# Orders of their own for five more iterations of a hand-ordered transformer-block kernel

## The chip, the cores and the metric

The kernel runs on one core of a Trainium2 chip. The metric is the device time of one launch in microseconds, the median of several runs. TensorE (PE) multiplies, VectorE (DVE), ScalarE (ACT) and GpSimd (POOL) work on what it leaves, SyncE (SP) issues most of the DMAs.

## The reference, cut

Two layers over 64 batches of 256 rows by 256 columns, each of a gated cross-attention (16 heads, 120 context rows) and a gated mixture of eight experts. In the first mixture every expert sees every row; in the last the router picks two of eight for each of the first 512 rows (two batches).

```
x = x + jnp.tanh(g_xattn[0]) * _L0_xattn_ref(_layernorm(x), ctx_1024, ...)
x = x + jnp.tanh(g_ffn[0])   * _L0_ffn_ref(_layernorm(x), ...)
x = x + jnp.tanh(g_xattn[1]) * _L1_xattn_ref(_layernorm(x), ctx_1024, ctx_1024, ...)
x = x + jnp.tanh(g_ffn[1])   * _L1_ffn_ref(_layernorm(x), ...)
```

The last line acts on the first two batches' 512 rows alone, the routed ones; the others pass.

## The kernel before, in words

Each batch goes through six groups of steps, named by a letter. `n` loads it and makes the queries, keys and values of the first attention (`n_load`, `n_stat`, `n_norm`, `n_tr`, `n_ctx`, `n_k`, `n_q`, `n_v`, `n_max`, `n_maxt`, `n_res`); `x` is that attention (`x_st` scores and exponentials, `x_pv` the weighted values, `x_mul` their scaling on VectorE, `x_hi` the split into two parts on ScalarE and GpSimd, `x_out`); `p` norms and gates for the experts; `y` is the eight experts (`y_ffn`) and the second attention (`y_k`, `y_v`, `y_tr3`, `y_q`, `y_max`, `y_maxt`, `y_st`, `y_pv`, `y_mul`, `y_hi`); `z` ends it (`z_hi`, `z_out`). `m` is the routed mixture over batches 0 and 1 once all batches are in: `m_gu` 0 to 15 (two for each expert), `m_sig`, `m_dn` 0 to 7, and the loads `m_weights` and `m_dnw`.

In one iteration of the loop five batches are in work: `n` of batch i + 1, `x` and `p` of i, `y` of i - 1, `z` of i - 2. There are 67 iterations: -1 to 2 written out, 3 to 62 in a hardware loop, 63, 64 and 65 written out (`run` and `one`). The order of the steps is a hand-written table, `ORDER`. Each engine walks that same list and takes the steps that it has a function for, so the table sets every engine's own queue; engines wait for each other by semaphores. An iteration at an end leaves out the steps that have no batch. Iterations 63, 64 and 65, in which `m` runs beside the rest, have tables of their own in `TAIL`.

The matmuls of most steps write one of four PSUM banks, the ring (`g`), chosen by the job's place in `ORDER`; `m` jobs get the bank that was used longest ago. A step that fills a bank waits until the fill before it in that bank has been emptied by ScalarE or VectorE (`to_fill`). The weights' split into a high and a low part (`split`, lines 610 and 1127, five pieces) hangs on steps of the first two iterations: its fourth and fifth pieces, the two halves of the expert weights `ew`, come after `x_pv` 1 and `x_pv` 2 of iteration 0. Both go through one staging buffer, and the fifth is loaded once the fourth is split (`STAGE_FREE`).

Of the kernel before, what the change touches and what calls it, by code (L numbers as in the profile page):

```python
# [62 lines left out]
TAIL = {
    B - 1: (
        ("m_load", 0), ("x_st", 0), ("y_k", 0), ("y_ffn", 0), ("z_hi", 1), ("y_ffn", 1), ("y_ffn", 2), ("y_ffn", 3),
        ("y_ffn", 4), ("z_out", 0), ("y_ffn", 5), ("y_ffn", 6), ("y_ffn", 7), ("x_st", 1), ("x_pv", 0), ("x_pv", 1),
        ("m_stat", 0), ("y_stat3", 0), ("x_mul", 0), ("x_hi", 0), ("x_st", 2), ("y_v", 0), ("y_norm3", 0), ("x_mul", 1),
        ("y_tr3", 0), ("y_res", 0), ("x_st", 3), ("x_pv", 2), ("m_norm", 0), ("m_coef", 0), ("m_coef", 1), ("x_hi", 1),
        ("x_mul", 2), ("x_pv", 3), ("m_zero", 0), ("m_dnb", 0), ("m_tr", 0), ("m_coef", 2), ("m_coef", 3), ("x_mul", 3),
        ("x_hi", 2), ("y_q", 0), ("x_hi", 3), ("x_out", 0), ("y_max", 0), ("x_out", 1), ("m_tr", 1), ("x_out", 2),  # L70
        ("m_ct", 0), ("y_max", 1), ("x_out", 3), ("m_bias", 0), ("m_gu", 0), ("p_stat", 0), ("p_norm", 0), ("y_maxt", 0),
        ("y_maxt", 1), ("p_tr2", 0), ("m_gu", 1), ("p_gate", 0), ("y_st", 0), ("p_lg", 0), ("p_load", 0), ("y_st", 1),
        ("y_pv", 0), ("y_mul", 0), ("p_wt", 0), ("y_pv", 1), ("p_eb", 0), ("y_mul", 1), ("p_ctx", 0), ("y_hi", 0),
        ("m_sig", 0), ("m_sig", 1),
    ),
    B: (
        ("y_k", 0), ("y_ffn", 0), ("z_hi", 1), ("y_ffn", 1), ("y_ffn", 2), ("y_ffn", 3), ("y_ffn", 4), ("z_out", 0),
        ("y_ffn", 5), ("y_ffn", 6), ("y_ffn", 7), ("m_gu", 2), ("y_stat3", 0), ("y_v", 0), ("m_dnw", 0), ("m_dnw", 1),
        ("y_norm3", 0), ("y_tr3", 0), ("m_sig", 2), ("m_gu", 3), ("y_res", 0), ("y_q", 0), ("m_dn", 0), ("m_weights", 2),
        ("m_sig", 3), ("y_max", 0), ("m_gu", 4), ("y_max", 1), ("m_sig", 4), ("m_dn", 1), ("m_weights", 3), ("y_maxt", 0),  # L80
        ("y_maxt", 1), ("m_gu", 5), ("m_sig", 5), ("y_st", 0), ("m_gu", 6), ("y_st", 1), ("m_gu", 7), ("y_pv", 0),
        ("y_mul", 0), ("y_pv", 1), ("m_dn", 2), ("m_weights", 4), ("m_sig", 6), ("m_sig", 7), ("y_mul", 1), ("y_hi", 0),
    ),
    B + 1: (
        ("m_gu", 8), ("z_hi", 1), ("z_out", 0), ("m_dn", 3), ("m_weights", 5), ("m_sig", 8), ("m_gu", 9), ("m_sig", 9),
        ("m_gu", 10), ("m_dn", 4), ("m_weights", 6), ("m_sig", 10), ("m_gu", 11), ("m_sig", 11), ("m_gu", 12), ("m_dn", 5),
        ("m_weights", 7), ("m_sig", 12), ("m_gu", 13), ("m_sig", 13), ("m_gu", 14), ("m_dn", 6), ("m_sig", 14), ("m_gu", 15),
        ("m_sig", 15), ("m_dn", 7), ("m_out", 0), ("m_out", 1),
    ),
}  # L90
# [57 lines left out]
class Signal:  # L150
# [1293 lines left out]
```

How the kernel before makes its waits and increments, by code:

```python
    def wait(self, eng, i, k):  # L156
        value = i * self.per + k
        if isinstance(value, int) and value <= 0:
            return
        eng.wait_ge(self.sem, value)
# [19 lines left out]
    def reached(self, eng, sems, job, value):  # L181
        if not isinstance(value, int) or value > 0:
            eng.wait_ge(sems[BANK[job]], value)
# [238 lines left out]
        @block.sync  # L422
# [1 line left out]
            def load_split(n):  # L424
                if n >= 2:
                    sp.wait_ge(split_lo, STAGE_FREE[n])
                if n == 1:
                    for row, a, block in wo_blocks:
                        blocks = staged(n).rearrange("p (k n) -> p k n", n=D)[row:row + 32, a::2, :]
                        sp.dma_start(blocks, block).then_inc(stage_in[STAGES[n]], 16)
                else:
                    sp.dma_start(staged(n), splits[n][0]).then_inc(stage_in[STAGES[n]], 16)
# [4 lines left out]
            for dst, src in ((tg, gates), (bo_tg, bo), (bo1_tg, bo1)):  # L437
                sp.dma_start(dst[:], src.partition_broadcast(P)).then_inc(small_in, 16)
            for dst, src in ((gate_b_s, gate_b), (bqkv1_s[:], bqkv1), (rw_s, router_w), (idx_s, router_idx), (gu_b_s, gu_b)):
                sp.dma_start(dst[:], src).then_inc(small_in, 16)
            load_split(1)
            sp.wait_ge(const_done, EB_ZEROED)
            for r in EB_ROWS:
                sp.dma_start(eb_s[r:r + NE, :], eb).then_inc(eb_in, 16)
# [99 lines left out]
            def y_k(i, _):  # L544
                if first(i):
                    pool.wait_ge(masks_done, 1)
                ring.empty(pool, i, Y_K)
```

## Time and profile before

| | us |
|---|---|
| median of 3 runs | 3806.58 |
| lowest, highest | 3801.39, 3808.2 |
| the profiled execution, its own time | 3805.2 |
| its span in the trace | 3803.1 |
| TensorE busy in the span | 3720.8 |
| VectorE, ScalarE, GpSimd busy | 2654.5, 1751.8, 1382.1 |

Busy time of TensorE counts work at the granted clock: at the lower level the same matmul is busy for longer. A wait is listed with the instruction that ended it.

### The profile page before, as it was taken

Reading aid. Unit: us, or ns where it says so; the run is one execution under the profiler, and the core shown is the slowest. Engines: PE = TensorE matmul, PEld = TensorE weight load, DVE = VectorE, ACT = ScalarE, POOL = GpSimd, SP = SyncE. Lnnn points to the kernel's source line nnn. Section 1 sums busy time; section 2 is a strip of 40 time slices with the busy share of each in tenths; the row PEclk is TensorE's granted clock in tenths of the full one; section 3 lists DMA queues with packets and bytes.
Section 4 is the critical chain, followed back from the end, with each engine's and each line's share of the span. In section 5 each row is a group of like instructions: output and inputs, shape, how many; then the busy total and the mean of one; then the engine's idle time right before and its main releaser. Section 6 shows DMA issues by size and latency. Waiting matters only on the chain.

```text
span 3803.1 us, 96516 instructions
## 1 busy us (share of the span) xinstructions
PE 3720.8 (98%) x34836; PEld 2975.4 (78%) x34836; DVE 2654.5 (70%) x5694; ACT 1751.8 (46%) x3371; POOL 1382.1 (36%) x1333
## 2 busy tenths in 40 slices
PE   6999999999999999999999999999999999999988
PEld 5788878878878878878878887887887887887854
DVE  4676776777777677677677677677677767767754
ACT  4445445445444444444444544544544444444421
POOL 3334333333333333433433433333333333343323
PEclk8999999999999999999999999999999999999989
DMA  2000000000000000000000000000000000000001
GB/s 91 14 17 9 15 16 9 15 16 13 11 16 13 11 16 13 11 16 14 12 15 16 9 15 16 9 15 16 9 15 16 13 11 16 13 11 16 26 19 53
DMA packets 58915, 64.81 MB, mean 17 GB/s; under 512 B 5344, under 2 KB 55808, under 8 KB 58240
## 3 DMA queue, kind: packets, MB, share of 16 engines
q10 hardware_dynamic: 34688, 32.52, 2.8%
q1 hardware_dynamic: 24192, 31.81, 2.5%
q8 instruction: 24, 0.39, 0.0%
q14 instruction: 11, 0.09, 0.0%
HBM read 47.01 MB, written 17.30 MB: 17 GB/s over the span
## 4 chain that ended last, share of the span: by engine, by line
PE 84%; DVE 10%; issue 2%; POOL 2%; DVEq 1%; ACT 0%; POOLq 0%; ACTq 0%
PE g L795 25%; PE g L801 15%; PE scores L795 10%; PE scores L897 6%; PE g L955 6%; DVE xn L1153 4%; PE g L864 4%; PE g L964 3%; PE scores L948 3%; PE scores L929 3%; DVE y_nm L1231 3%; PE g L815 3%; PE scores L901 2%; PE g L875 1%; POOL y_rstd L517 1%
## 5 line engine op out<-in xcount | busy, mean ns | idle before, releaser
L734 ACT ACTIVATE prob<-scores 120x1024 f32<-120x1024 f32 x512 | 510.2, 1022 | 498.5 <-PE scores L901 324.3
L1292 DVE SCALAR_TENSOR_TENSOR x<-g,lg_w,x 128x256 f32<-128x256 f32 x1024 | 483.2, 482 | 61.4 <-PE g L795 35.2
L570 POOL TENSOR_TENSOR q_lo<-an,q_hi 128x512 fp32r<-128x512 f32 x256 | 330.1, 1290 | 350.0 <-ACT q_hi L767 350.0
L636 ACT CAST q_hi<-g 128x512 fp32r<-128x512 f32 x256 | 150.0, 586 | 583.9 <-PE g L795 583.8
L795 PE MATMUL g<-ew_hi,yT_hi 128*128 128x512 f32 x1024 | 412.3, 403 | 0.0
L515 POOL TENSOR_TENSOR y_rstd<-y_mv,eps 128x2 f32<-128x2 f32 x128 | 25.0, 195 | 1049.2 <-DVE y_mv L1148 1049.2
L795 PE MATMUL g<-ew_lo,yT_hi 128*128 128x512 f32 x1024 | 401.7, 392 | 0.0
L795 PE MATMUL g<-ew_hi,yT_lo 128*128 128x512 f32 x1024 | 400.1, 391 | 0.0
L1231 DVE TENSOR_REDUCE x_nm<-g 128x4 f32<-128x480 f32 x512 | 310.4, 648 | 102.6 <-PE g L864 102.6
L1231 DVE TENSOR_REDUCE y_nm<-g 128x4 f32<-128x480 f32 x512 | 300.8, 650 | 112.0 <-PE g L875 111.9
L565 POOL TENSOR_TENSOR q_lo<-q_full,q_hi 128x512 fp32r<-128x512 f32 x256 | 328.6, 1304 | 37.9 <-ACT q_full L668 37.9
L549 POOL TENSOR_TENSOR kbd_hi<-k_hi,own_row 128x480 fp32r<-128x480 f32 x64 | 63.2, 987 | 754.4 <-DVE k_lo L1217 754.4
L1196 DVE TENSOR_TENSOR an<-g,inv 128x512 f32<-128x512 f32 x256 | 176.3, 689 | 226.9 <-ACT inv L757 148.2
L795 PE MATMUL scores<-wo_hi,q_hi 128*128 128x256 f32 x1024 | 307.2, 300 | 0.5 <-POOL q_lo L570 0.5
L795 PE MATMUL g<-xT_hi,wq_hi 128*128 128x256 f32 x1024 | 293.2, 286 | 0.3 <-DVE wq_lo L1127 0.3
L795 PE MATMUL scores<-wo_lo,q_hi 128*128 128x256 f32 x1024 | 287.7, 281 | 0.0
L795 PE MATMUL scores<-wo_hi,q_lo 128*128 128x256 f32 x1024 | 287.5, 281 | 0.0
L795 PE MATMUL g<-xT_hi,wq_lo 128*128 128x256 f32 x1024 | 286.9, 280 | 0.0
L795 PE MATMUL g<-xT_lo,wq_hi 128*128 128x256 f32 x1024 | 286.0, 279 | 0.0
L636 ACT CAST xT_hi<-g 128x512 fp32r<-128x512 f32 x64 | 37.6, 587 | 531.7 <-PE g L815 531.7
L955 PE MATMUL g<-prob,vx 120*32 120x256 f32 x4096 | 268.9, 380 | 0.0
L1153 DVE TENSOR_SCALAR xn<-x,y_mv,y_rstd 128x256 f32<-128x256 f32 x256 | 215.8, 883 | 72.0 <-POOL y_rstd L517 72.0
(213 smaller groups left out, 9904.8 us busy)
## 6 DMA issues: line engine op xcount, KB each, us to landing
x_in<-in_x ACTq DMA_DIRECT2D x64, 256.0 KB, 2.9
out<-y_x SPq DMA_DIRECT2D x64, 256.0 KB, 2.1
ctx_in<-in_ctx ACTq DMA_DIRECT2D x128, 120.0 KB, 2.4
wk_s<-in_gu SPq DMA_DIRECT2D x8, 512.0 KB, 3.7
vx<-in_ew SPq DMA_DIRECT2D x2, 1024.0 KB, 5.1
wk_s<-in_wk SPq DMA_DIRECT2D x1, 1024.0 KB, 5.4
prob<-in_wq SPq DMA_DIRECT2D x1, 1024.0 KB, 7.9
wv_s<-in_wv SPq DMA_DIRECT2D x1, 1024.0 KB, 10.6
```

The lines of the kernel that those rows point to most:

```text
L565: g.tensor_tensor(flat(q[1][:, 2 * c:2 * c + 2, :]), q_full[:, c % 2, :], flat(q[0][:, 2 * c:2 * c + 2, :]).bitcast(F32), ALU.subtract).th ...
L570: g.tensor_tensor(q[1][:, 2 * h:2 * h + 2, :], an[:, 2 * (h % 2):2 * (h % 2) + 2, :], q[0][:, 2 * h:2 * h + 2, :].bitcast(F32), ALU.subtra ...
L636: a.copy(dst, ring.bank(job)[:, 0:cols]).then_inc(done.sem, 1)
L734: a.activation(prob[:, e % 2].rearrange("p o u s -> p (o u s)"), scores[0:NK, banks, :].rearrange("p o c -> p (o c)"), ACT.Exp, scale=scal ...
L795: ins = t_.matmul(out_, lhsT[u], rhs[v], start=first and n == 1, stop=last and n == 3 * len(terms))
L801: ins = t_.matmul(out_, lhsT, rhs, start=n == 0, stop=n == len(terms) - 1)
L897: t_.matmul(scores[0:NK, o, cols], keys(rows, p)[a], queries(rows, p)[b], start=a + b == 0, stop=False)
L955: ins = t_.matmul(ring.bank(X_PV[g])[32 * j:32 * j + 32, a * S:(a + 1) * S], vx[0:NK, col:col + 32], prob[:, g % 2, j % 2, j // 2, :], sta ...
L1153: ins = v.tensor_scalar(dst[:, t, :], src[:, t, :], mv[:, t, 0:1], rs[:, 1, t:t + 1], ALU.subtract, ALU.mult)
L1196: ring.has_emptied(v.tensor_tensor(an[:, 2 * (g % 2):2 * (g % 2) + 2, :], ring.bank(X_PV[g])[:].rearrange("p (a s) -> p a s", a=2), inv[:, ...
L1231: ring.has_emptied(v.tensor_reduce(heads, ring.bank(job[1])[:, 0:4 * NK].rearrange("p (h n) -> p h n", h=4), AX_X, ALU.max, negate=True), ...
L1292: ins = v.scalar_tensor_tensor(out=x1[:, t, :], in0=ring.bank(Y_FFN[j])[:, o * D:(o + 1) * D], scalar=lg_w[:, t, 2 * n + o:2 * n + o + 1], ...
```

## The change

The table `TAIL` becomes `ENDS` and gets entries for iterations -1, 0 and 1; those of 63, 64 and 65 are new orders of the same steps. The entry of -1 is the order that the iteration has now. `ORDER`, the loop, iteration 2, the buffers and the wait code stay; the banks of `m` jobs follow from the new tables.

```diff
-TAIL = {
+ENDS = {
+    -1: (
+        ("n_load", 0), ("n_stat", 0), ("n_norm", 0), ("n_tr", 0), ("n_ctx", 0), ("n_k", 0), ("n_q", 0), ("n_q", 1),
...
+    0: (
...
+    1: (
...
-    return [(name, k, batch[name[0]]) for name, k in TAIL.get(m, ORDER) if batch[name[0]] is not None]
+    return [(name, k, batch[name[0]]) for name, k in ENDS.get(m, ORDER) if batch[name[0]] is not None]
...
-            one(None, None, 0, None, None, setup=setup)
-            one(0, None, 1, 0, None, setup=setup_x)
-            one(1, 0, 2, 1, None)
+            one(None, None, 0, None, None, -1, setup=setup)
+            one(0, None, 1, 0, None, 0, setup=setup_x)
+            one(1, 0, 2, 1, None, 1)
```

In iteration 0 the order was `x_st` 0, `n_load`, `n_stat`, `n_norm`, `n_tr`, `x_st` 1, and so on. Now `n_load` is first, the norm comes after `x_mul` 1, and `n_tr` after `x_hi` 3, with `x_out` 0 and `n_ctx` between the third and fourth `x_pv`; near its end `n_max` 1, `n_v` 0 and `n_max` 2 come ahead of the gate's `p_lg`. VectorE's queue of iteration 0 before, from the statistics of batch 1 (`x_st`, `x_mv`) to the scaled heads (`an`); `ew_lo` is a half of the expert weights:

```order
L1144 BN_STATS x_st<-x_in 128x6 x2
L1148 BN_AGGR x_mv<-x_st 128x2 x2
L1153 TENSOR_SCALAR xn<-x_in,x_mv,x_rstd 128x256 x2
L1183 TENSOR_TENSOR xT_lo<-g,xT_hi 128x512
L1127 TENSOR_TENSOR ew_lo<-vx,ew_hi 128x2048
L1196 TENSOR_TENSOR an<-g,inv 128x512 x2
L1127 TENSOR_TENSOR ew_lo<-vx,ew_hi 128x2048
L1196 TENSOR_TENSOR an<-g,inv 128x512 x2
```

The same stretch of VectorE's queue now:

```order
L1170 BN_STATS x_st<-x_in 128x6 x2
L1174 BN_AGGR x_mv<-x_st 128x2 x2
L1222 TENSOR_TENSOR an<-g,inv 128x512
L1153 TENSOR_TENSOR ew_lo<-vx,ew_hi 128x2048
L1222 TENSOR_TENSOR an<-g,inv 128x512
L1179 TENSOR_SCALAR xn<-x_in,x_mv,x_rstd 128x256 x2
L1153 TENSOR_TENSOR ew_lo<-vx,ew_hi 128x2048
L1222 TENSOR_TENSOR an<-g,inv 128x512 x2
L1209 TENSOR_TENSOR xT_lo<-g,xT_hi 128x512
```

The first scaling stands ahead of the first half of the weights, and the norm and the low part of the transposed batch behind scalings.

In iteration 1 `y_max` 0 and 1 follow each other, between `x_out` 0 and `x_out` 1; `p_tr2` comes after `n_q` 1, with `n_k` 1, `n_q` 2 and `n_q` 3 behind it; `x_hi` 0 comes ahead of `x_pv` 1; `n_k` 0 ahead of `x_hi` 2; and `y_mul` 0 and `y_pv` 0 ahead of `n_max` 2. TensorE's queue of iteration 1 before, around the maxima of the second attention's scores (`kbd` are the spread keys, `wo` the output weights of `x_out`):

```order
L795 MATMUL scores<-wo_hi,q_lo 128x256
L795 MATMUL scores<-wo_lo,q_hi 128x256
L875 MATMUL g<-kbd_hi,q_hi 128x240 x8
L795 MATMUL scores<-wo_hi,q_hi 128x256
L795 MATMUL scores<-wo_hi,q_lo 128x256
```

The same place now:

```order
L821 MATMUL scores<-wo_hi,q_lo 128x256
L821 MATMUL scores<-wo_lo,q_hi 128x256
L901 MATMUL g<-kbd_hi,q_hi 128x240 x16
L821 MATMUL scores<-wo_hi,q_hi 128x256
L821 MATMUL scores<-wo_hi,q_lo 128x256
```

The eight products of `y_max` 1 moved up to those of `y_max` 0, over two `x_out` steps.

In iteration 63 six `y_ffn` steps and `z_out` come ahead of `x_st` 0, `y_max` and the mixture's set-up (`m_tr`, `m_ct`, `m_bias`, `m_coef`) are placed anew, and `m_gu` 1 and `y_pv` 1 go to the end. In 64 `y_v` and `y_k` are moved, `m_gu` 2 comes after `z_out`, `m_gu` 3 between `y_norm3` and `y_tr3`, `m_dn` 0 and 1 around `y_max` 0, and `m_gu` 8 and 9 come into it from 65, where `m_gu` 14 and 15 stand ahead of `m_dn` 6. TensorE's queue at the end of iteration 64 before (`prob` into `g` is `y_pv`; `vx` or `wv_s` with `w1k_s` or `w1v_s` is `m_dn`, `vx` with `wk_s` is `m_gu`; `w` and `q` into `scores` is `z_out`):

```order
L933 MATMUL scores<-y_nmT,ident_y 120x256 x4
L801 MATMUL g<-vx,wk_s 128x512 x4
L964 MATMUL g<-prob,vx 32x256 x16
L801 MATMUL g<-w1k_s,vx 128x256 x8
L801 MATMUL g<-vx,wk_s 128x512 x4
L795 MATMUL scores<-w_hi,q_hi 128x256
```

The same place now, with the first rows of iteration 65:

```order
L959 MATMUL scores<-y_nmT,ident_y 120x256 x4
L990 MATMUL g<-prob,vx 32x256 x8
L827 MATMUL g<-vx,wk_s 128x512 x4
L827 MATMUL g<-w1k_s,vx 128x256 x8
L990 MATMUL g<-prob,vx 32x256 x8
L827 MATMUL g<-vx,wk_s 128x512 x8
L827 MATMUL g<-w1v_s,wv_s 128x256 x8
L827 MATMUL g<-w1k_s,vx 128x256 x8
L827 MATMUL g<-vx,wk_s 128x512 x8
L821 MATMUL scores<-w_hi,q_hi 128x256
```

The two halves of `y_pv` stand apart, and six mixture steps (three pairs: `m_gu` 8 and 9, `m_dn` 3 and 4, `m_gu` 10 and 11) come between the second and `z_out`, where there was one.

## Rows read from the trace of the kernel before

**Rows 1.** The page: TensorE's granted clock, tenths of full speed, 40 slices.

```profile
PEclk8999999999999999999999999999999999999989
```

**Rows 2.** Busy time by stretch: length, each engine, granted clock, DMA share, GB/s.

```profile
41.49:99.34 57.85, 41.74 (x338) 32.95 (x338) 24.83 (x44) 23.20 (x42) 20.08 (x16) 0.82 0.11 37
99.34:154.38 55.04, 54.84 (x530) 44.12 (x530) 35.76 (x80) 25.99 (x50) 20.81 (x20) 1.00 0.03 11
...
3601.37:3671.70 70.33, 56.44 (x465) 40.98 (x464) 45.74 (x107) 21.11 (x41) 12.02 (x15) 0.92 0.09 28
3671.70:3803.10 131.40, 110.42 (x454) 69.79 (x454) 67.55 (x127) 21.74 (x35) 44.74 (x37) 0.92 0.15 48
...
154.38:3601.37 3446.99, 3435.43 (x32943) 2769.02 (x32942) 2463.87 (x5308) 1643.14 (x3172) 1271.02 (x1220) 1.00 0.04 14
```

**Rows 3.** Timeline of TensorE, iteration 0: start, us, [idle before <- releaser].

```profile
48.70 1.12 PE L815 MATMUL g<-ident,xn 128*128 128x128 f32 x4 [6.01 <-DVE xn L1153]
...
61.59 0.57 PE L897 MATMUL scores<-q_hi,kT_hi 64*120 64x256 f32 x2 [5.34 <-ACT prob L734]
...
70.33 3.51 PE L801 MATMUL g<-ctxT,wk_s 128*128 128x120 f32 x16 [2.13 <-DVE an L1196]
```

**Rows 4.** Timeline of ScalarE and VectorE, iteration 0.

```profile
55.06 1.89 ACT L610 CAST ew_hi<-vx 128x2048 fp32r<-128x2048 f32 x1
...
59.90 0.62 ACT L767 CAST q_hi<-an 128x512 fp32r<-128x512 f32 x1 [2.96 <-DVE an L1196]
...
56.98 2.29 DVE L1127 TENSOR_TENSOR ew_lo<-vx,ew_hi 128x2048 fp32r<-128x2048 f32 x1 [5.82 <-ACT ew_hi L610]
```

**Rows 5.** DMA issues of the first 110 us: KB each, median us to landing.

```profile
vx<-in_ew SPq DMA_DIRECT2D x2, 1024.0 KB, 5.1
```

**Rows 6.** Timeline of VectorE, iteration 1.

```profile
116.65 0.73 DVE L1153 TENSOR_SCALAR xn<-x,y_mv,y_rstd 128x256 f32<-128x256 f32 x2
...
128.86 2.35 DVE L1231 TENSOR_REDUCE y_nm<-g 128x4 f32<-128x480 f32 x4 [0.64 <-PE g L875]
...
137.57 2.65 DVE L1153 TENSOR_SCALAR xn<-x,y_mv,y_rstd 128x256 f32<-128x256 f32 x2 [1.09 <-POOL y_rstd L517]
...
149.97 0.72 DVE L1202 STREAM_TRANSPOSE turned<-g 128x512 f32<-128x512 f32 x1 [0.23 <-PE g L964]
...
151.47 0.45 DVE L1209 STREAM_TRANSPOSE an<-y_an 128x256 f32<-128x256 f32 x1
```

**Rows 7.** Timeline of TensorE, iteration 1: the keys `n_k` 1, and what follows.

```profile
138.12 1.94 PE L801 MATMUL g<-ctxT,wk_s 128*128 128x120 f32 x16
139.90 0.27 PE L887 MATMUL g<-ident,y_nm 128*128 128x128 f32 x1
```

**Rows 8.** TensorE's waits in iteration 63: us in total, times, longest.

```profile
PE g L815 <- DVE xn L1153: 4.7, 2, 2.8
PE g L875 <- DVE q_lo L1217: 3.1, 1, 3.1
```

**Rows 9.** TensorE's waits in iterations 64 and 65.

```profile
PE g L815 <- DVE xn L1153: 3.3, 1, 3.3
PE g L801 <- issue: 2.9, 1, 2.9
PE g L964 <- ACT prob L734: 2.1, 1, 2.1
...
PE scores L795 <- DVE q_lo L1302: 1.9, 1, 1.9
```

**Rows 10.** Timeline of TensorE at the end: `m_gu` 15 and `m_dn` 7.

```profile
3789.41 3.60 PE L801 MATMUL g<-vx,wk_s 128*128 128x512 f32 x8
3795.94 3.69 PE L801 MATMUL g<-w1v_s,wv_s 128*128 128x256 f32 x16 [2.94 <-issue]
```

**Rows 11.** Four-us stretches of iteration 64: after short gaps, after a 2.12 us gap.

```profile
3712.00:3716.00 4.00, 2.73 (x14) 1.01 (x12) 2.39 (x4) 0.63 (x1) 1.47 (x2) 1.00 0.00 0
...
3740.00:3744.00 4.00, 4.00 (x14) 3.25 (x13) 0.88 (x2) 0.98 (x3) 3.77 (x3) 0.65 0.00 0
```

**Rows 12.** DMA issues of the last 132 us: KB each, median us to landing.

```profile
wk_s<-in_gu SPq DMA_DIRECT2D x6, 512.0 KB, 3.4
```

More of the change, by code:

```diff
@@ L62 @@
 AHEAD = {"n": 1, "x": 0, "p": 0, "y": -1, "z": -2, "m": 0}
-TAIL = {
-    B - 1: (
[L65 to L74, printed above, removed]
-    ),
-    B: (
[L77 to L82, printed above, removed]
@@ new lines @@
+ENDS = {
+    -1: (
+        ("n_load", 0), ("n_stat", 0), ("n_norm", 0), ("n_tr", 0), ("n_ctx", 0), ("n_k", 0), ("n_q", 0), ("n_q", 1),
+        ("n_q", 2), ("n_k", 1), ("n_q", 3), ("n_max", 0), ("n_max", 1), ("n_v", 0), ("n_max", 2), ("n_maxt", 0),
+        ("n_max", 3), ("n_v", 1), ("n_maxt", 1), ("n_res", 0),
+    ),
+    0: (
+        ("n_load", 0), ("x_st", 0), ("n_stat", 0), ("x_st", 1), ("x_pv", 0), ("x_mul", 0), ("x_pv", 1), ("x_hi", 0),
+        ("x_mul", 1), ("n_norm", 0), ("x_st", 2), ("x_st", 3), ("x_hi", 1), ("x_pv", 2), ("x_mul", 2), ("x_hi", 2),
+        ("x_out", 0), ("n_ctx", 0), ("x_pv", 3), ("x_mul", 3), ("x_hi", 3), ("n_tr", 0), ("n_k", 0), ("x_out", 1),
+        ("x_out", 2), ("x_out", 3), ("p_stat", 0), ("n_q", 0), ("n_q", 1), ("n_q", 2), ("p_norm", 0), ("n_k", 1),
+        ("p_tr2", 0), ("n_q", 3), ("p_load", 0), ("p_gate", 0), ("n_max", 0), ("n_max", 1), ("n_v", 0), ("n_max", 2),
+        ("n_maxt", 0), ("p_lg", 0), ("n_max", 3), ("n_v", 1), ("p_wt", 0), ("n_res", 0), ("p_ctx", 0), ("n_maxt", 1),
+        ("p_eb", 0),
+    ),
+    1: (
+        ("n_load", 0), ("x_st", 0), ("y_v", 0), ("x_st", 1), ("y_k", 0), ("y_ffn", 0), ("n_stat", 0), ("y_ffn", 1),
+        ("n_norm", 0), ("n_ctx", 0), ("y_ffn", 2), ("y_ffn", 3), ("y_ffn", 4), ("y_ffn", 5), ("y_ffn", 6), ("y_ffn", 7),
+        ("n_tr", 0), ("x_pv", 0), ("x_mul", 0), ("y_stat3", 0), ("x_hi", 0), ("x_pv", 1), ("y_norm3", 0), ("x_mul", 1),
+        ("x_st", 2), ("x_st", 3), ("x_pv", 2), ("y_tr3", 0), ("x_hi", 1), ("x_mul", 2), ("y_res", 0), ("x_pv", 3),
+        ("y_q", 0), ("x_mul", 3), ("n_k", 0), ("x_hi", 2), ("x_hi", 3), ("x_out", 0), ("y_max", 0), ("y_max", 1),
+        ("x_out", 1), ("y_maxt", 0), ("x_out", 2), ("x_out", 3), ("p_stat", 0), ("n_q", 0), ("n_q", 1), ("y_maxt", 1),
+        ("p_norm", 0), ("p_tr2", 0), ("n_k", 1), ("n_q", 2), ("n_q", 3), ("n_max", 0), ("p_gate", 0), ("y_st", 0),
+        ("n_max", 1), ("p_lg", 0), ("n_v", 0), ("y_st", 1), ("p_load", 0), ("y_mul", 0), ("y_pv", 0), ("n_max", 2),
+        ("n_res", 0), ("p_wt", 0), ("n_max", 3), ("n_maxt", 0), ("n_v", 1), ("y_pv", 1), ("n_maxt", 1), ("p_ctx", 0),
+        ("p_eb", 0), ("y_mul", 1), ("y_hi", 0),
+    ),
+    B - 1: (
+        ("m_coef", 0), ("m_coef", 1), ("m_load", 0), ("y_k", 0), ("y_ffn", 0), ("z_hi", 1), ("y_ffn", 1), ("y_ffn", 2),
+        ("y_ffn", 3), ("z_out", 0), ("y_ffn", 4), ("m_zero", 0), ("y_ffn", 5), ("m_stat", 0), ("x_st", 0), ("y_ffn", 6),
+        ("y_ffn", 7), ("x_st", 1), ("x_pv", 0), ("y_stat3", 0), ("x_pv", 1), ("m_coef", 2), ("x_mul", 0), ("x_mul", 1),
+        ("x_hi", 0), ("x_st", 2), ("m_norm", 0), ("y_v", 0), ("y_norm3", 0), ("x_st", 3), ("y_tr3", 0), ("x_pv", 2),
+        ("y_res", 0), ("m_coef", 3), ("x_hi", 1), ("x_mul", 2), ("x_pv", 3), ("x_mul", 3), ("m_tr", 0), ("x_hi", 2),
+        ("y_q", 0), ("m_ct", 0), ("m_tr", 1), ("m_dnb", 0), ("x_hi", 3), ("x_out", 0), ("y_max", 0), ("m_bias", 0),
+        ("x_out", 1), ("x_out", 2), ("y_max", 1), ("x_out", 3), ("p_stat", 0), ("m_gu", 0), ("p_norm", 0), ("y_maxt", 0),
+        ("y_maxt", 1), ("p_tr2", 0), ("p_gate", 0), ("y_st", 0), ("p_lg", 0), ("p_load", 0), ("y_st", 1), ("y_pv", 0),
+        ("y_mul", 0), ("p_wt", 0), ("m_gu", 1), ("p_eb", 0), ("p_ctx", 0), ("y_hi", 0), ("y_pv", 1), ("y_mul", 1),
+    ),
+    B: (
+        ("m_sig", 0), ("y_ffn", 0), ("y_ffn", 1), ("z_hi", 1), ("y_v", 0), ("y_ffn", 2), ("y_ffn", 3), ("m_sig", 1),
+        ("y_ffn", 4), ("y_ffn", 5), ("y_ffn", 6), ("y_ffn", 7), ("z_out", 0), ("y_stat3", 0), ("m_gu", 2), ("y_k", 0),
+        ("m_sig", 2), ("y_res", 0), ("y_norm3", 0), ("m_dnw", 1), ("m_gu", 3), ("m_dnw", 0), ("y_tr3", 0), ("y_q", 0),
+        ("m_dn", 0), ("m_sig", 3), ("y_max", 0), ("m_weights", 2), ("m_dn", 1), ("y_maxt", 0), ("y_max", 1), ("y_maxt", 1),
+        ("m_weights", 3), ("m_gu", 4), ("m_gu", 5), ("m_sig", 4), ("m_sig", 5), ("y_st", 0), ("m_gu", 6), ("y_st", 1),
+        ("y_mul", 0), ("y_pv", 0), ("y_hi", 0), ("m_gu", 7), ("m_dn", 2), ("y_pv", 1), ("m_sig", 6), ("m_sig", 7),
+        ("m_weights", 4), ("y_mul", 1), ("m_gu", 8), ("m_gu", 9),
@@ L83 @@
     ),
     B + 1: (
[L85 to L88, printed above, removed]
+        ("m_sig", 8), ("m_dn", 3), ("m_sig", 9), ("z_hi", 1), ("m_weights", 5), ("m_dn", 4), ("m_weights", 6), ("m_gu", 10),
@@ L89 @@
+        ("m_gu", 11), ("m_sig", 10), ("m_sig", 11), ("z_out", 0), ("m_gu", 12), ("m_dn", 5), ("m_weights", 7), ("m_sig", 12),
+        ("m_gu", 13), ("m_sig", 13), ("m_gu", 14), ("m_gu", 15), ("m_dn", 6), ("m_sig", 14), ("m_sig", 15), ("m_dn", 7),
+        ("m_out", 0), ("m_out", 1),
     ),
@@ L108, with end_banks @@
 BANK = {job: at % NG for at, job in enumerate(JOBS)}
-TAIL_JOBS = {j: [job for job in ring_jobs(TAIL[j]) if job[0][0] == "m" or 0 <= j + AHEAD[job[0][0]] < B] for j in TAIL}
-TAIL_OF = {job: j for j in TAIL for job in TAIL_JOBS[j] if job[0][0] == "m"}
-def tail_banks():
+END_JOBS = {j: [job for job in ring_jobs(ENDS[j]) if job[0][0] == "m" or 0 <= j + AHEAD[job[0][0]] < B] for j in ENDS}
+END_OF = {job: j for j in ENDS for job in END_JOBS[j] if job[0][0] == "m"}
+def end_banks():
     used = {bank: bank for bank in range(NG)}
-    for at, job in enumerate((job for j in TAIL for job in TAIL_JOBS[j]), NG):
+    for at, job in enumerate((job for j in ENDS for job in END_JOBS[j]), NG):
         if job not in BANK:
@@ L119, in tail_banks @@
         used[BANK[job]] = at
-tail_banks()
+end_banks()
 def fills(bank, j):
-    if j in TAIL:
-        return [job for job in TAIL_JOBS[j] if BANK[job] == bank]
+    if j in ENDS:
+        return [job for job in END_JOBS[j] if BANK[job] == bank]
     return [job for job in JOBS if BANK[job] == bank and 0 <= j + AHEAD[job[0][0]] < B]
@@ L206, in m_full @@
         for job in jobs:
-            self.full(eng, TAIL_OF[job], job)
+            self.full(eng, END_OF[job], job)
     def m_empty(self, eng, *jobs):
         for job in jobs:
-            self.empty(eng, TAIL_OF[job], job)
+            self.empty(eng, END_OF[job], job)
     def has_filled(self, ins, job):
```

## The prediction

> **What bounds the kernel now.** I read the stretches first: the granted clock over the whole span, then busy time by iteration. TensorE is 98 to 100% busy everywhere but at the two ends, and only there does its clock fall below the full level [rows 1]. From iteration 2 to 62 it works 3435.4 of 3447.0 us at clock 1.00 [rows 2]: the matmuls set the time there, and no order of the same work changes it. So I look at four stretches, in each of which the span is matmul work, idle TensorE, and work done at the lower of its two levels (1.2 instead of 2.4 GHz). Iteration 0 (57.85 us) is idle for 16.1 and has a mean clock of 0.82; iteration 1 (55.04) is idle for 0.2; iteration 63 (70.33) for 13.9; iterations 64 and 65 with the end (131.40) for 21.0, both at 0.92 [rows 2]. All that can be won is some 51 us of idle time, plus what the low level costs: (1 - 0.82) x 57.85 = 10.4, 5.6 and 10.5 us at most. In iteration 1 nothing can be won, only lost.
>
> **Iteration 0: 7 us less.** Idle TensorE stands in front of three steps [rows 3]: 6.0 us before the transposes of batch 1, which block the queries' scores behind them until its load, statistics and norm are done; 5.3 before the last scores, and 2.1 before the keys. Behind the second lie ScalarE and VectorE: ScalarE waited 2.96 us for the scaled heads `an`, because VectorE had the first 2.29 us piece of the expert weights' split in front of them [rows 4]. In the new order `x_mul` 0 stands ahead of that piece, the load is asked for ahead of the first scores, and the transposes come after the fourth. Worked forward from 41.5: the second scores follow the first exponential (44), the fourth start at 51.5 instead of 61.6. Then a wait takes the place of those removed. The second piece reuses the staging buffer of the first; its DMA can start when the first piece is split (52.1) and takes 5.1 us [rows 5], so ScalarE casts it at 57.3, 1.89 us, and VectorE needs 2.29 more [rows 4]: 61.6. `x_mul` 2 and 3 stand behind that, with a cast and a reciprocal between them, and `n_tr` needs the bank that `x_mul` 3 empties: 64.9. TensorE has nothing from 59.6 to then, idle 5 us, and the keys after it run at the low level, as before. The last `x_out` ends at 73.7 instead of 79.4. The rest to iteration 1 took 20.0; walked with the gate's small steps on VectorE now behind `n_max` 2, it takes 17.5. Together 8.2; I take 7, for waits that the walk does not see. Bounds 2 (the weights land late, the low level lasts) and 11.
>
> **Iteration 1: 8 us more.** Four places lose cover. (a) `y_max` 1 now stands right behind `y_max` 0; each fills all four ring banks, and VectorE takes 2.35 us to empty them [rows 6]: TensorE idles 2.0 to 2.4, where two `x_out` steps stood between. The Trainium skill (Perfetto Trace Analysis, Matmuls) asks that independent groups rotate through banks so that emptying one overlaps the next; it speaks against this place, and by it this piece is the full 2.4, without it 0, and the sum 3783 or 3781; the 2.35 us of emptying agree with it. (b) Between the last `x_out` and `p_tr2` stand two `n_q` and a transpose; before, three `n_q` and `n_k` 1, 1.8 us of it `n_k` alone [rows 7]. The norm that `p_tr2` waits for still takes 2.65 us, against 0.73 where GpSimd is quiet [rows 6], so 2.5 to 3 us open. (c) `y_mul` 0, four instructions from 149.97 to 151.92 [rows 6], now precedes `n_max` 2 on VectorE, and `n_max` 3 needs the banks that the latter empties: 1.95 and one of the four reductions (0.6), 2.6. (d) The fourth scores wait for an exponential that a cast has been put in front of: 1.2. Of the 8 to 9 us some would have been waited for anyway; the walk ends 7.3 later. Two or three of the gaps are over 2 us, after which the clock may fall. I take 8, with bounds 4 and 13. It cannot be below 0: the stretch has 0.2 us idle.
>
> **Iteration 63: 7 us less.** The largest waits were 4.7 us for two norms and 3.1 for `y_max` 0 behind the queries' low part [rows 8]. `x_st` 0 now stands behind six expert steps, `m_tr`, `m_ct` and `m_bias` are spread between the heads, and `m_gu` 1 covers the expert bias. Walked through, nine pieces of idle are left: 0.6 (the first step now follows the copy of the context directly), 0.3, 1.7, 1.3, 2.0, 1.5, 1.9 and 0.3, 9.5 together, against 13.9. The 1.7 is this: the four norm instructions of the mixture and the two of `y_norm3` fall upon GpSimd's `q_lo` and `y_res`, and such norms take 2.65 us, not 0.73 [rows 6]. The Trainium skill (SBUF — State Buffer, Who interferes with whom) says that a VectorE `tensor_scalar` in its two-port mode and a GpSimd instruction block each other for the whole instruction; by that rule the piece is 1.7, without it about 0.3, and the sum 3783 or 3782; the trace's 0.73 and 2.65 agree with it. With 4.4 us less idle and half of the 5.6 of the low level back, 7; bounds 2 and 11.
>
> **Iterations 64 and 65: 17 us less.** Here one order differs from the other in what covers a wait. Before, TensorE stood 3.3 us for a norm, 2.9 at the very end, 2.1 between two halves of `y_pv`, 1.9 before `z_out` [rows 9]. Now `m_gu` 3 stands between norm and transposes; `m_gu` 7 and `m_dn` 2 between the `y_pv` halves; four of the mixture's matmul steps, some 3.5 us each, before `z_out`; and at the end `m_gu` 14 and 15 come before `m_dn` 6, whose 3.6 us cover the chain from `m_gu` 15 to `m_dn` 7, which was 2.94 open [rows 10]. What I find left: 0.2 to 1 at the transposes, 2.1 before `y_q`, then 1.0, 1.3, 0.9 and 2.5 around `y_max` and `m_dn`, 8.5 in all against 21.0, so 12.5 less. The low level costs up to 10.5 now. Gaps of 0.9 to 1.4 left the clock at 1.00; after 2.1 it fell to a mean of 0.65 [rows 11]. Of the new gaps two are that long, so I let it cost 6 and win 4.5. SyncE waits in turn for ring fills before each weight load, so each of those moves with its `m_dn`; a load of 512 KB takes 3.4 us [rows 12], and in the walk each is asked for at least 7 us before its use. Bounds 9 and 21.
>
> **Sum.** -7 + 8 - 7 - 17 = -23. The profiled execution took 3805.2 us, so 3782; the median of the runs is 1.4 above it, so about **3783**.
>
> **The rivals.** *The opening holds.* If the four gaps of iteration 1 lie under a queue that I think empty (3 of 8 us lost) and the tail reaches its better bound, 3783 - 5 - 5 = 3773; for it, that the stretch is fully busy now, which hides how much slack the others have; against it, (a) is plain. *The tail gives half.* If the waits of `y` in iteration 64, between `y_q` and the second `y_maxt`, grow because VectorE empties mixture banks in between, and the clock stays low over them, the two tail stretches bring 12 instead of 24: 3795. For it: VectorE is behind nearly every wait there [rows 8, 9]. *The orders do nothing*, for instance because the gaps move from one step to the next with their sum unchanged: 3806. *Slower.* One mechanism: from its first 2.4 us gap, halfway through iteration 1, TensorE stays at the low level, since a gap over 2 us comes again every ten microseconds; the 24 us of work behind it take 24 more, and in the last three iterations the 8 us that I let the clock win don't come: 3783 + 24 + 8 = 3815. It ends on the other side if the level costs over 31 us more than I gave it. Against it: iterations 64 and 65 have such gaps now, and their mean clock is 0.92 [rows 2].
>
> **How the numbers follow.** The forecast has 0.52, the opening that holds 0.18, half a tail 0.18, nothing 0.07, slower 0.05. A measurement of this kernel can tell some 0.2%, 7.6 us, from no change. Faster by more: 0.52 + 0.18 + 0.18 less a small part of the last that ends near 3800, 0.87; within: 0.08; slower: 0.05. For the range I take the bounds of the four terms: all good ones together give -39, all bad ones +2; with 2 in 10 left out, from 3767 to 3800.
>
> **What would show it.** In the changed profile the loop must stay at 56.5 us an iteration with no waits. Iteration 0 should show one wait of about 5 us before `n_tr`, with the cast of the second weight piece behind a DMA. Iteration 1 should last about 63 us, with TensorE idle before `y_max` 1, `p_tr2` and `n_max` 3; if it lasts 55, that term is wrong. Iteration 63 should take some 63, and 64 with 65 some 114, with nothing idle in front of the last `m_dn` and no wait after the second `y_pv`. If the clock is below full in more than a quarter of the last 130 us, the tail's gain was overrated.

## The result and the profile after

The changed kernel takes 3789.38 us (median of 7 runs, 3787.53 to 3792.91) against 3801.77 for the kernel before on the same chips: 12.4 us less by the medians; ratio 0.9962, interval 0.9952 to 0.9971, some 14 us. The profiled execution spans 3787.4 us, 15.7 less than the one of before. The whole-span clock no longer shows a slice below nine tenths at either end [rows 1]:

```profile
PEclk9999999999999999999999999999999999999999
```

Busy time by stretch, with the columns of [rows 2]: iteration 0, 1, 2 to 62, 63, then 64 and 65 with the end. Iteration 63 now begins with `y_k`, so its stretch is cut behind the last transposes of 62.

```profile
41.60:92.48 50.88, 38.69 (x339) 30.62 (x340) 24.51 (x43) 23.33 (x43) 20.07 (x16) 0.90 0.13 42
92.48:160.31 67.83, 58.76 (x530) 46.49 (x530) 37.48 (x80) 26.00 (x50) 20.72 (x20) 0.95 0.03 9
160.31:3607.85 3447.54, 3436.70 (x32941) 2771.46 (x32940) 2465.57 (x5308) 1643.11 (x3172) 1270.59 (x1220) 1.00 0.04 14
3607.85:3671.60 63.75, 55.49 (x464) 40.33 (x464) 42.77 (x107) 21.82 (x42) 12.27 (x15) 0.92 0.09 30
3671.60:3787.40 115.80, 104.54 (x458) 66.28 (x454) 68.88 (x127) 21.09 (x34) 45.30 (x37) 0.95 0.16 55
```

Length less busy time is idle TensorE; the same matmuls busy for longer ran at the lower level. So each stretch splits in two:

| stretch | before | after | change | of it idle | of it clock | forecast |
|---|---|---|---|---|---|---|
| iteration 0 | 57.85 | 50.88 | -7.0 | -3.9 | -3.1 | -7 |
| iteration 1 | 55.04 | 67.83 | +12.8 | +8.9 | +3.9 | +8 |
| 2 to 62, and the time ahead of 0 | 3488.48 | 3489.14 | +0.7 | | | 0 |
| iteration 63 | 70.33 | 63.75 | -6.6 | -5.6 | -1.0 | -7 |
| 64, 65, end | 131.40 | 115.80 | -15.6 | -9.7 | -5.9 | -17 |

**Iteration 0.** The timelines of TensorE, ScalarE and VectorE where [rows 3, 4] showed three long waits:

```profile
64.81 1.09 PE L841 MATMUL g<-ident,xn 128*128 128x128 f32 x4 [5.46 <-DVE an L1222]
```

```profile
57.42 1.90 ACT L636 CAST ew_hi<-vx 128x2048 fp32r<-128x2048 f32 x1 [2.12 <-DMA vx<-in_ew]
```

```profile
59.35 2.29 DVE L1153 TENSOR_TENSOR ew_lo<-vx,ew_hi 128x2048 fp32r<-128x2048 f32 x1 [5.59 <-ACT ew_hi L636]
61.56 0.68 DVE L1222 TENSOR_TENSOR an<-g,inv 128x512 f32<-128x512 f32 x1
```

One long wait is left (the next is 2.27 us, before the fourth scores): the cast of the second weight piece waits for its load, its low part for the cast, the scaled heads stand behind that, and the transposes need their bank.

**Iteration 1.** TensorE's waits (in total, times, longest), and two four-us stretches, each from the end of a 2.5 us wait:

```profile
PE g L890 <- DVE x_nm L1257: 2.5, 1, 2.5
PE g L901 <- DVE y_nm L1257: 2.5, 1, 2.5
PE g L841 <- DVE xn L1179: 1.5, 1, 1.5
PE scores L923 <- ACT prob L760: 1.4, 2, 1.2
PE g L913 <- ACT q_full L694: 1.2, 1, 1.2
```

```profile
126.38:130.38 4.00, 3.96 (x25) 3.77 (x26) 2.35 (x4) 0.27 (x1) 0.48 (x1) 0.59 0.00 0
...
154.49:158.49 4.00, 4.00 (x9) 2.15 (x9) 1.42 (x3) 0.27 (x1) 0.00 (x0) 0.58 0.00 0
```

`n_max` 3, `y_max` 1, `p_tr2`, the fourth scores and `y_maxt` 1 wait, where nothing waited before; and twice the clock is at 0.6 of full for four us, (1 - 0.59) x 4, some 1.65 us each time.

**The last three iterations.** TensorE's waits in 63, then in 64 and 65, where [rows 8, 9] showed 4.7, 3.1, 3.3 and 2.9; and its last two `m_dn` [rows 10]:

```profile
PE g L841 <- DVE xn L1179: 1.9, 2, 1.1
PE scores L955 <- ACT prob L760: 1.5, 1, 1.5
PE g L1083 <- DVE y_nm L1257: 1.5, 1, 1.5
PE g L821 <- DVE yT_lo L1209: 1.4, 1, 1.4
```

```profile
PE g L913 <- DVE y_nm L1257: 2.6, 1, 2.6
PE g L821 <- DVE yT_lo L1209: 1.6, 1, 1.6
PE g L827 <- DVE y_nm L1257: 1.4, 1, 1.4
PE g L901 <- issue: 1.1, 1, 1.1
PE g L901 <- ACT y_nmT L741: 1.0, 1, 1.0
```

```profile
3776.83 3.62 PE L827 MATMUL g<-w1k_s,vx 128*128 128x256 f32 x16
3780.28 3.62 PE L827 MATMUL g<-w1v_s,wv_s 128*128 128x256 f32 x16
```

Nothing is idle in front of the last `m_dn`, and after the second `y_pv` (3736.5) TensorE waits nowhere.

### The profile page after: what moved, and what is told of

Its sections match the earlier page's. It is cut to its first block, busy times and chain, and to the rows that moved or that the text cites. A ratio compares the mean times of both kernels' runs of the same rounds, so it can differ in the third digit from the quotient of the medians.

```text
span 3787.4 us, 96515 instructions
## 1 busy us (share of the span) xinstructions
PE 3715.2 (98%) x34836; PEld 2972.8 (78%) x34836; DVE 2656.0 (70%) x5694; ACT 1751.9 (46%) x3371; POOL 1382.3 (36%) x1333
## 2 busy tenths in 40 slices
DMA packets 58915, 64.81 MB, mean 17 GB/s; under 512 B 5344, under 2 KB 55808, under 8 KB 58240
## 4 chain that ended last, share of the span: by engine, by line
PE 84%; DVE 10%; issue 2%; POOL 1%; DVEq 1%; ACT 0%; POOLq 0%
PE g L821 25%; PE g L827 15%; PE scores L821 10%; PE scores L923 6%; PE g L981 6%; DVE xn L1179 4%; PE g L890 4%; PE g L990 3%; PE scores L974 3%; DVE y_nm L1257 3%; PE scores L955 3%; PE g L841 3%; PE scores L927 2%; PE g L901 1%; POOL y_rstd L543 1%
```

## The experiments

The question was why iteration 1 lost 12.8 us and not 8, whether each wait there has the cause that the prediction gave it, and whether the waits in 0, 64 and 65 have theirs. Single executions are compared by their stretches. Iteration 0 with the same order and hooks (the steps on which the weights' splits hang) lasted 50.9 to 53.5 us in the profiles, the tail (iteration 63 to the end, cut as in the table) 176.9 to 179.6 with the same order, so a single time says little below 3 us; iteration 1 with one order repeated to 0.1.

**Iteration 1 by the loop's order.**

```diff
-    1: (
-        ("n_load", 0), ("x_st", 0), ("y_v", 0), ("x_st", 1), ("y_k", 0), ("y_ffn", 0), ("n_stat", 0), ("y_ffn", 1),
...
-    ),
```

> The changed kernel with the entry of iteration 1 taken out: that iteration follows the loop's order again; the new orders of iterations 0, 63, 64 and 65 stay. In the changed kernel iteration 1 lasts 67.8 us against 55.0 before. Theory (its own order makes the four gaps, 8.7 us, and the 3.4 us of low clock after them): the stretch falls back to 55 to 56 us with under 1 us idle, and the time to 3789.4 - 12.8 = 3776.6. Rival (the gaps belong to the state in which the shorter iteration 0 leaves the engines, and come under any order): the stretch stays above 63 us and the time at 3785 to 3790.

3774.58 us (5 runs), ratio to the kernel before 0.9925 (0.9912 to 0.9939). The stretch of iteration 1:

```profile
93.40:148.50 55.10, 54.89 (x529) 44.13 (x529) 36.52 (x81) 25.66 (x49) 20.80 (x20) 1.00 0.04 11
```

55.10 us with 0.2 idle and a full clock, behind the new iteration 0. The order of iteration 1 alone makes the loss, and this version beats both kernels.

**The maxima of the scores taken apart.**

```diff
-("y_max", 0), ("y_max", 1), ("x_out", 1), ("y_maxt", 0), ("x_out", 2), ("x_out", 3)
+("y_max", 0), ("x_out", 1), ("y_maxt", 0), ("x_out", 2), ("y_max", 1), ("x_out", 3)
```

> The changed kernel with one step of iteration 1 moved back: y_max 1 between x_out 2 and x_out 3 instead of right behind y_max 0. Theory: its 2.50 us wait goes, and with it the low clock behind it (0.59 over 4 us, 1.65 us), so the stretch of iteration 1 goes from 67.8 to 63.7, and the waits at y_maxt 1, p_tr2 and n_max 3 keep their 1.2, 1.5 and 2.5 us. Rival (the gap only moves, since VectorE's reductions then stand nearer to the norm): those three grow by 2 to 2.5 us together, and the stretch stays above 66.5.

The stretch is 70.66, not shorter but 2.8 longer. TensorE and GpSimd there:

```profile
127.17 0.39 PE L821 MATMUL scores<-wo_hi,q_hi 128*128 128x256 f32 x1 [3.03 <-POOL q_lo L596]
```

```profile
122.89 1.79 POOL L584 TENSOR_TENSOR kmx<-kT_hi,half 128x960 fp32r<-128x960 f32 x1 [1.79 <-ACT kT_hi L662]
124.63 2.48 POOL L596 TENSOR_TENSOR q_lo<-an,q_hi 128x512 fp32r<-128x512 f32 x2
```

The stretch is the rival's, the place is neither's: `x_out` 1 now waits 3.03 us for GpSimd, whose queue in the new order has `kmx` (the spread keys of `n_k` 0) ahead of the last two `q_lo`. In the changed kernel those two end at 126.86, and `x_out` 1 starts at 126.92: two chains end together there, and the list of waits names one.

**The norm's transposes later.**

```diff
-("n_q", 1), ("y_maxt", 1), ("p_norm", 0), ("p_tr2", 0), ("n_k", 1), ("n_q", 2), ("n_q", 3)
+("n_q", 1), ("p_norm", 0), ("n_q", 2), ("n_k", 1), ("y_maxt", 1), ("p_tr2", 0), ("n_q", 3)
```

> The changed kernel with iteration 1 as it is but for y_maxt 1 and p_tr2, which come behind n_q 2 and n_k 1 again, with the norm ahead of them. Theory: the 1.16 and 1.49 us waits in front of them go (the norm's two instructions take 2.6 us beside GpSimd's or 0.7 without), 2.65 us; the clock was 1.00 behind them, so nothing more comes back: stretch 65.2. Rival (VectorE and ScalarE are as late one step on): the waits stand before n_q 3 or the gate instead, stretch 67 to 68.

Stretch 62.97, 4.9 less: both waits are gone, 2.65 us, and more came back than the theory said. The rest is the clock: `n_max` 3 still waits 2.50 us, but behind it the clock is full, where it was 0.58. Whether the edit kept it full or chance did, one profile does not show.

```profile
151.76:155.76 4.00, 4.00 (x30) 2.16 (x30) 1.41 (x3) 1.04 (x3) 0.00 (x0) 1.00 0.02 4
```

**`n_max` 2 moved: ahead of `y_mul` 0, then further up.**

```diff
-("n_v", 0), ("y_st", 1), ("p_load", 0), ("y_mul", 0), ("y_pv", 0), ("n_max", 2)
+("n_v", 0), ("y_st", 1), ("p_load", 0), ("n_max", 2), ("y_mul", 0), ("y_pv", 0)
```

> The changed kernel with one step of iteration 1 moved back: n_max 2 ahead of y_mul 0 and y_pv 0. Theory: the 2.51 us wait of n_max 3 goes and with it the low clock behind it (0.52 over 3.5 us, 1.7 us): stretch 63.6. Rival: with the maxima first, y_pv 0 empties its bank later and the wait moves to y_pv 1 or n_maxt 1: stretch above 66.

Stretch 67.97: the rival. Instead of 2.51 us at `n_max` 3 there are 2.19 at `n_maxt` 0, for a bank that `wT` (of `p_wt`) empties.

```diff
-("n_v", 0), ("y_st", 1), ("p_load", 0), ("y_mul", 0), ("y_pv", 0), ("n_max", 2)
+("n_v", 0), ("n_max", 2), ("y_st", 1), ("p_load", 0), ("y_mul", 0), ("y_pv", 0)
```

> The changed kernel with one step of iteration 1 moved on all engines: n_max 2 right behind n_v 0, so that y_st 1 and y_pv 0 stand between n_max 2 and n_max 3, as in the loop; before, n_max 2 ahead of y_mul 0 alone gave the wait to the step behind (2.19 us instead of 2.51). Theory (what covered n_max 3 was TensorE's work between the two, 2 to 3 us of it, and not VectorE's order): no wait over 0.5 us at n_max 3 or behind it, and the low clock goes: stretch 67.8 - 2.5 - 1.7 = 63.6. Rival (VectorE has too much to do at that place whatever the order): a wait of 2 us or more stands before y_pv 1, n_maxt or the context, stretch above 66.

Stretch 67.91, and the rival again, with a wait of 2.28 us in the same place. VectorE's queue shows it:

```profile
153.00 0.72 DVE L1228 STREAM_TRANSPOSE turned<-g 128x512 f32<-128x512 f32 x1
...
155.62 0.41 DVE L1305 TENSOR_TENSOR wT<-g,wT 8x256 fp32r<-8x256 f32 x1 [0.68 <-ACT wT L732]
156.07 1.22 DVE L1257 TENSOR_REDUCE x_nm<-g 128x4 f32<-128x480 f32 x2
```

`y_mul` 0 (from 153.00) and `wT` stand ahead of the last maxima wherever `n_max` 2 is.

**The heads ahead of the keys, the maxima apart.**

```diff
-("x_mul", 3), ("n_k", 0), ("x_hi", 2), ("x_hi", 3), ("x_out", 0), ("y_max", 0), ("y_max", 1), ("x_out", 1), ...
+("x_mul", 3), ("x_hi", 2), ("x_hi", 3), ("n_k", 0), ("x_out", 0), ("y_max", 0), ("x_out", 1), ...
```

> The changed kernel with two edits in iteration 1: y_max 1 between x_out 2 and x_out 3, as in the run that left TensorE waiting 3.03 us for q_lo instead of 2.50 us for y_nm, and x_hi 2 and x_hi 3 ahead of n_k 0, as the loop has them. Theory (two chains end at the same moment: VectorE's emptying of y_max 0 and GpSimd's queue, where kmx, 1.79 us, stands ahead of the last two q_lo, 2.5 us; taking away one shows the other): now neither wait is left before y_max 1 or x_out 1, at most 0.5 us, the low clock behind it goes too, and the stretch is 67.8 - 2.5 - 1.7 = 63.6. Rival (the attention heads are late for a reason ahead of GpSimd, ScalarE's casts or the fourth scores): x_out 1 still waits 1.5 us or more, stretch above 66.

`x_out` 1 no longer waits, so the queue of GpSimd was the cause of the 3.03. But the stretch is 67.74, not the theory's 63.6: the wait at `p_tr2` grew from 1.49 to 2.01, and two smaller ones have come, the first before `y_max` 0 behind the low part of the keys, which now come later:

```profile
124.90 0.50 PE L901 MATMUL g<-kbd_hi,q_hi 32*128 32x240 f32 x8 [1.13 <-DVE kT_lo L1209]
127.80 0.33 PE L913 MATMUL g<-ident,y_nm 128*128 128x128 f32 x1 [0.79 <-DVE y_nm L1257]
```

**Half of the iteration by each order.** The first kernel keeps the new order up to `x_out` 3 and has the loop's behind it; the second the other way round.

```diff
-("x_out", 3), ("p_stat", 0), ("n_q", 0), ("n_q", 1), ("y_maxt", 1), ("p_norm", 0), ("p_tr2", 0), ("n_k", 1), ...
+("x_out", 3), ("p_stat", 0), ("n_q", 0), ("n_q", 1), ("n_q", 2), ("p_norm", 0), ("n_k", 1), ("y_maxt", 1), ...
```

> The changed kernel with iteration 1 by its own order up to x_out 3 and by the loop's order behind it. Theory (each half makes its own gaps): behind x_out 3 nothing is left of the waits before y_maxt 1 (1.16), p_tr2 (1.49) and n_max 3 (2.51) and of the low clock behind the last (1.7), 6.9 us together, while y_max 1 keeps its 2.5 us and the 1.65 of low clock: stretch 67.8 - 6.9 = 60.9. Rival (VectorE comes out of the first half so late that the second half waits under any order): waits of 2 us or more stay behind x_out 3, stretch above 64.

```profile
PE g L901 <- DVE y_nm L1257: 2.5, 1, 2.5
PE scores L923 <- ACT prob L760: 1.4, 2, 1.2
```

```diff
-("n_load", 0), ("x_st", 0), ("y_v", 0), ("x_st", 1), ("y_k", 0), ("y_ffn", 0), ("n_stat", 0), ("y_ffn", 1), ...
+("x_st", 0), ("y_k", 0), ("y_ffn", 0), ("n_load", 0), ("n_stat", 0), ("y_ffn", 1), ("n_norm", 0), ("y_ffn", 2), ...
```

> The changed kernel with iteration 1 by the loop's order up to x_out 3 and by its own order behind it. Theory (each half makes its own gaps): the fourth scores' 1.20, y_max 1's 2.50 and the 1.65 of low clock go, 5.4 us; the second half keeps its 5.2 us of waits and 1.7 of low clock: stretch 67.8 - 5.4 = 62.4. Rival (the second half's waits are the first half's debt on VectorE): they shrink below 3 us too, and the stretch is under 60.

```profile
PE g L890 <- DVE x_nm L1257: 2.5, 1, 2.5
PE g L913 <- ACT q_full L694: 1.2, 1, 1.2
PE g L913 <- DVE y_nm L1257: 0.8, 1, 0.8
```

60.62 (7.2 less; theory 6.9) and 61.44 (6.4 less; theory 5.4). The halves make their own waits: together 13.6, a little more than the loss of 12.8. Inside a half, taking apart the maxima or moving `n_max` 2 only moved the wait to another step; the later `p_tr2` alone brought something.

**The weights' second half later in iteration 0.** This run and the two after it leave the entry of iteration 1 out. `AFTER_X` names the steps of iteration 0 on which the splits hang.

```diff
-AFTER_X = (("x_pv", 1), ("x_pv", 2), ("x_out", 1), ...
+AFTER_X = (("x_pv", 1), ("x_out", 2), ("x_out", 1), ...
```

> The changed kernel without the entry of iteration 1 (3774.6 us), and with the cast and the low part of the second half of the expert weights hung on x_out 2 of iteration 0 instead of x_pv 2. In the changed kernel n_tr waits 5.46 us there. Theory (that wait is the queue behind the second half, which itself waits for its load): it falls below 1 us, n_k behind it no longer takes 3.6 us at the low clock but 2, and iteration 0 goes from 51.9 to 45 or 46; time 3768. Rival (the last scaled head and its bank would be as late without it): n_tr still waits 4 us or more and the time stays at 3774.

Iteration 0 lasts 46.54 us, 3768.81 in all:

```profile
61.09 0.63 PE L829 MATMUL g<-ident,xn 128*128 128x128 f32 x4 [0.97 <-DVE an L1210]
61.55 1.94 PE L815 MATMUL g<-ctxT,wk_s 128*128 128x120 f32 x16
```

The wait falls from 5.46 to 0.97 us, and the keys run at the full level (1.94 us where the changed kernel took 3.58). The queue behind the second half was the wait.

**`m_gu` 4 ahead of `y_maxt` 1 in iteration 64.**

```diff
-("y_max", 1), ("y_maxt", 1), ("m_weights", 3), ("m_gu", 4)
+("y_max", 1), ("m_weights", 3), ("m_gu", 4), ("y_maxt", 1)
```

> The changed kernel without the entry of iteration 1 (3774.6 us), and in iteration 64 m_gu 4 (3.6 us of matmuls) between y_max 1 and y_maxt 1, where TensorE waited 2.60 us for VectorE's reductions and then worked at clock 0.74 for 9.6 us. Theory (a matmul step that needs none of what is waited for covers the wait, which is what the new tail orders do): the 2.60 us wait goes and 2.5 us of low clock with it, time 3769.5. Rival (m_gu 4 needs banks that the same reductions empty, so that it waits in turn): the wait stands before m_gu 4, 1.5 us or more, and the time falls by 1 at most.

Between the two: the tail is 2.9 us shorter than without it (175.5 against 178.4; the last run below, with the same edit, has 175.3). `m_gu` 4 itself waits 1.37 us for the reductions, and `y_maxt` 1 then 0.85 for the bank that `m_gu` 4 held, 2.22 in place of 2.60:

```profile
PE g L815 <- DVE y_nm L1245: 2.7, 2, 1.4
...
PE g L901 <- DVE q_full L1393: 0.8, 1, 0.8
```

Most of the gain is the clock over the four us behind: 1.00 behind `m_gu` 4's wait, here and in the last run below, where it was 0.50 to 0.66 behind the wait of `y_maxt` 1 (2.60 to 2.70 us) in all eleven profiles with `m_gu` 4 in its place.

**`m_gu` 15 back behind `m_dn` 6.**

```diff
-("m_gu", 14), ("m_gu", 15), ("m_dn", 6), ("m_sig", 14), ("m_sig", 15), ("m_dn", 7)
+("m_gu", 14), ("m_dn", 6), ("m_sig", 14), ("m_gu", 15), ("m_sig", 15), ("m_dn", 7)
```

> The changed kernel without the entry of iteration 1 (3774.6 us), and in iteration 65 m_gu 15 back behind m_dn 6, as before the change. Theory (the 2.94 us wait in front of the last m_dn was the chain from m_gu 15 to it, which m_dn 6 covers in the new order): the wait comes back, 2.9 to 3.0 us, all of it on the path, as nothing is behind it: 3777.5. Rival (the waits in 64 had pushed the chain, and without them the last m_dn is free anyway): 3774.6, wait under 1 us.

```profile
3763.31 3.60 PE L815 MATMUL g<-vx,wk_s 128*128 128x512 f32 x8
3769.84 6.73 PE L815 MATMUL g<-w1v_s,wv_s 128*128 128x256 f32 x16 [2.94 <-issue]
```

The wait is back to the hundredth, so `m_dn` 6 was its cover. But the tail is 5.4 us longer (183.8), not 2.9: the last `m_dn` ran at the low level, 6.73 us where it took 3.69 behind the same 2.94 before [rows 10].

**The three gains together:** iteration 1 by the loop's order, the later split, `m_gu` 4 moved (the edits above).

> The changed kernel without the entry of iteration 1, with the second half of the expert weights split at x_out 2 of iteration 0 and with m_gu 4 ahead of y_maxt 1 in iteration 64. Each alone gave, in its stretch, 12.8, some 5 to 6 and 2.9 us. Theory (the stretches are apart and add up): 3789.4 - 12.8 - 5.5 - 2.9 = 3768, that is 0.991 of the kernel before. Rival (the clock at the end falls again where the wait was only cut in two): 3771.

3768.03 us (4 runs), ratio 0.9906 (0.9889 to 0.9922): the sum holds. Iterations 0 and 1:

```profile
41.27:87.51 46.24, 36.83 (x338) 28.83 (x338) 24.59 (x43) 23.70 (x43) 20.09 (x16) 0.96 0.14 46
87.51:142.62 55.11, 54.89 (x529) 44.13 (x529) 36.56 (x81) 25.65 (x49) 20.87 (x20) 1.00 0.04 11
```

## Why the prediction was right, and where it was not

The direction, the range and the totals of three of the four terms hold; one term was mis-sized, and that is most of the 6 us between 3783 and 3789. As a change, 23 us were forecast and 12 to 16 measured (medians 12.4, profiles 15.7): the runs of the kernel before that stand beside the result have a median of 3801.77, where the prediction started from 3806.58. Two of the sums are not right as they stand: the pieces of iteration 63 are eight and make 9.6, and the four bad bounds make 0, not +2; neither moves the forecast.

**Iteration 1, +8 forecast, +12.8 measured: the step that failed.** The four waits came where they were named and near their price: (a) 2.50 us against 2.0 to 2.4; (b) 2.65 against 2.5 to 3, of it 1.49 at `p_tr2` for the norm and 1.16 one step earlier, at `y_maxt` 1, for a bank that ScalarE's copy `q_full` empties, which the prediction does not name; (c) 2.51 against 2.6; (d) 1.20 against 1.2; 8.9 together. Two sentences behind them were wrong. "Of the 8 to 9 us some would have been waited for anyway": none was, since the stretch had 0.2 us idle to give. And "the clock may fall" was given no price: it cost 3.9 us. The forecast was the gross sum with a discount where a surcharge belonged; the bound of 13 just held it.

**The cause of (a) was half seen.** VectorE's emptying was named, and the wait is there; GpSimd's queue, which ends in the same moment, was not, although `n_k` 0 ahead of `x_hi` 2 was among the moves of the new order. The Trainium skill (Perfetto Trace Analysis, Matmuls) asks that groups rotate through banks so that emptying overlaps; the wait that this rule foretold is there, but taking back that one step alone brought nothing here (70.66 against 67.83). For (c) too the place was right, and its cause more than the one step: `wT` beside `y_mul`.

**Iteration 0, -7 forecast, -7.0 measured.** Its steps were as walked: the cast at 57.42 (57.3 forecast), the transposes at 64.81 (64.9), the last `x_out` ending at 73.5 (73.7), a wait of 5.46 (5). But from there to iteration 1 it took 18.9, not 17.5: the 1.2 us taken off for what the walk does not see covered that. The later split shows that the wait has the cause given. The other profiles with this order have 51.3 to 53.5, so some 5 us against the 57.85 (of which there is one profile) is the usual gain; the changed kernel's own profile was the best of them, and its tail the longest, which cancels. That 7.0 met 7 to the tenth is luck.

**Iteration 63, -7 forecast, -6.6 measured,** but not with the split forecast: idle fell by 5.6 (4.4 forecast) and the clock gave back 1.0, not 2.8; its mean is still 0.92. The norm beside GpSimd cost 1.15 us where 1.7 was taken. VectorE's norms there, four of the mixture and two of `y_norm3`:

```profile
3627.92 3.23 DVE L1359 TENSOR_SCALAR wv_s<-wv_s,m_mv,m_rstd 128x256 f32<-128x256 f32 x4
3631.08 0.72 DVE L1179 TENSOR_SCALAR xn<-x,y_mv,y_rstd 128x256 f32<-128x256 f32 x2
```

The four fell upon GpSimd's `q_lo` and `y_res` and took 3.23 us; the two came when GpSimd was done, 0.72. In the kernel before, the same four fell between two instructions of GpSimd (3623.79 to 3628.15) and took 1.37:

```profile
3625.91 1.37 DVE L1333 TENSOR_SCALAR wv_s<-wv_s,m_mv,m_rstd 128x256 f32<-128x256 f32 x4
```

The Trainium skill's rule (SBUF — State Buffer, Who interferes with whom) agrees with these rows; no run took GpSimd's instructions away, so the lock itself is not shown.

**Iterations 64 and 65, -17 forecast, -15.6 measured.** The term of idle time was mis-sized: 9.7 less, not 12.5, because the walk's 8.5 us of remaining waits (7.7 measured) were set against 21.0, which holds 3.5 us behind the last matmul that no order changes. The clock gave back 5.9 where 4.5 was taken. That a mixture step covers what it is put in front of is shown for `m_dn` 6 by its run; for `y_pv` and `z_out` it is read from the missing waits alone. No run put the old orders of 0, 63 or 64 back, so their gains are read from the two traces. In 63 as in 64 and 65 the total is near because idle time and clock missed in opposite directions.

**The rivals.** The opening did not hold, and the tail gave 22 of 24 us, not half. "Slower" had the low level last from the first gap on; behind both gaps of 2.5 us the clock was back near full four us later (0.59, then 0.98 from 130.4 to 134; 0.58, then 1.00 from 158.5 to 162.5). The loop is unchanged: its 60 periods took 3390.5 us before and 3391.0 after.

## What to carry to other kernels

Where TensorE is fully busy, an order of its own can only lose: cut the profile into stretches, and give a new order only to those that have idle time or a low clock. Price a new gap with the clock behind it (here a 2.5 us wait cost up to 1.65 us more, and in one run nothing), and give no discount for waits that overlap unless the stretch has idle time now. When a single step put back brings nothing, look for a second queue that ends in the same moment before dropping the theory.
